# The last step of a recurrence worked in two halves, without the split of h

## The edit

In the last step VectorE adds the bias in two halves of 256 columns; ScalarE takes tanh half by half and makes no hT_hi; TensorE turns each half by two transposes, each half into a PSUM bank of its own (`HB[1]` for the first, `HB[0]` for the second); VectorE makes no hT_lo and adds each turned half to x1_f; SyncE stores each half (128 KB) once it is there. The other 127 steps are as before.

```diff
+        def half_of(h):
+            return slice(h * D // 2, (h + 1) * D // 2)
+        def last_turned(h):
+            return HB[1 - h][:, half_of(h)]
...
 sync
-                for s in range(0, G, 1 if last else G):
+                for s in range(0, G - 1 if last else G, 1 if last else G):
...
+                if last:
+                    rows = out[:, TIME - 1, :].rearrange("(c p) b -> p c b", p=P)
+                    for h in range(2):
+                        sp.wait_ge(out_ready, TIME + h)
+                        sp.dma_start(rows[:, 2 * h:2 * h + 2], x1_f[par][:, 2 * h:2 * h + 2, G - 1]).then_inc(stored[par], DMA)
...
-            sp.wait_ge(stored[1], DMA * (GROUPS // 2 - 1 + G))
+            sp.wait_ge(stored[1], DMA * (GROUPS // 2 - 1 + G + 1))
 scalar
+                    if last and s == G - 1:
+                        for h in range(2):
+                            act.wait_ge(zsum_ready, t + 1 + h)
+                            nc.scalar.activation(h_f[:, half_of(h)], z_f[:, half_of(h)], ACT.Tanh).then_inc(h_ready, 1)
+                        continue
 vector
+                    if last and s == G - 1:
+                        for h in range(2):
+                            nc.vector.tensor_tensor(z_f[:, half_of(h)], ZB[s % 2][:, half_of(h)], b_rows[:, half_of(h)], ALU.add)\
+                              .then_inc(zsum_ready, 1)
+                        for h in range(2):
+                            dve.wait_ge(ht_done, t + 1 + h)
+                            end = x1_f[par][:, 2 * h:2 * h + 2, s, :]
+                            nc.vector.tensor_tensor(end, last_turned(h).rearrange("p (c b) -> p c b", c=2), end, ALU.add)\
+                              .then_inc(out_ready, 1)
+                        continue
 tensor
+                    if end:
+                        for h in range(2):
+                            pe.wait_ge(h_ready, t + 1 + h)
+                            for k in range(2 * h, 2 * h + 2):
+                                mm = nc.tensor.transpose(HB[1 - h][:, bass.ts(k, P)], h_f[:, bass.ts(k, P)], ident[:])
+                            mm.then_inc(ht_done, 1)
+                        continue
...
-                    if end:
-                        continue
```

## The program it belongs to

```python
def _L1_cond_ref(x, h0, Wx, Wh, b):
    xW = jnp.einsum('ntd,dh->tnh', x, Wx) + b
    def step(h, xw_t):
        h_next = jnp.tanh(h @ Wh + xw_t)
        return (h_next, h_next)
    _, hs = jax.lax.scan(step, h0, xW)
    return jnp.swapaxes(hs, 0, 1)
x = x + _L0_cond_ref(x, cond_1024[:, None, :], ...)   # a convolution, projections and a decaying state
x = x + _L1_cond_ref(x, cond_1024, L1_cond_Wx, L1_cond_Wh, L1_cond_b)
```

## Where the time went without the edit

| what | value |
|---|---|
| time, median of 3 runs | 1171.95 us (1171.51 to 1173.2) |
| the profiled execution | 1172.83 us |
| its span in the profile | 1171.0 us, granted TensorE clock 0.999 |
| busy: PE, DVE, ACT, POOL | 99%, 59%, 48%, 30% |
| chain that ended last | PE 95%, DVE 2%, DMA 2% |
| stores of the last group | 4 of 256 KB, 2.2 us each from issue to landing |

### One profiled run, no edit

How to read it: one execution, slowest core, us unless ns; L and a number is a source line. 1 busy time by engine, 2 the same in 40 slices (tenths; PEclk the granted TensorE clock), 3 DMA queues, 4 the chain that set the end, 5 groups by cost and what they waited for, 6 DMA issues and landing times.

```text
span 1171.0 us, 16169 instructions
## 1 busy us (share of the span) xinstructions
PE 1156.6 (99%) x6000; PEld 964.9 (82%) x6000; DVE 693.5 (59%) x1110; ACT 566.9 (48%) x836; POOL 351.9 (30%) x202
## 2 busy tenths in 40 slices
PE   8999999999999999999999999999999999999997
PEld 8899999975888888888888888888888888888886
DVE  6667776666555556556555655555556555555553
ACT  3555666575445354445354545445353545454431
POOL 4300005023133333333333333333333333333330
PEclk9999999999999999999999999999999999999999
DMA  9998787612022222222222222222222222222202
GB/s 280 301 308 276 254 258 244 215 37 81 1 72 95 89 85 90 72 72 72 72 72 72 72 72 72 72 86 92 86 89 77 72 72 72 72 72 72 72 36 72
DMA packets 73762, 130.13 MB, mean 111 GB/s; under 512 B 3904, under 2 KB 32064, under 8 KB 73728
## 3 DMA queue, kind: packets, MB, share of 16 engines
q1 hardware_dynamic: 73728, 129.65, 34.8%
HBM read 96.08 MB, written 33.55 MB: 111 GB/s over the span
## 4 chain that ended last, share of the span: by engine, by line
PE 95%; DVE 2%; DMA 2%; issue 0%; POOL 0%; ACT 0%; POOLq 0%; SPq 0%; DVEq 0%
PE bank L867 10%; PE bank L875 10%; PE bank L876 10%; PE bank L861 10%; PE bank L879 10%; PE bank L860 10%; PE bank L776 8%; PE bank L915 5%; PE bank L793 5%; PE bank L836 3%; PE bank L842 3%; PE bank L850 2%; PE bank L851 2%; PE bank L811 2%; PE bank L808 2%; PE bank L809 2%
## 5 line engine op out<-in xcount | busy, mean ns | idle before, releaser
L409 POOL TENSOR_TENSOR x_lo<-x_f,x_hi 128x512 fp32r<-128x512 f32 x128 | 161.8, 1294 | 588.3 <-ACT x_hi L504 588.3
L531 ACT ACTIVATE h_f<-z_f 128x512 f32<-128x512 f32 x128 | 80.9, 632 | 296.9 <-DVE z_f L717 296.9
L875 PE MATMUL bank<-wh_hi,hT_hi 128*128 128x512 f32 x512 | 200.8, 392 | 0.0
L876 PE MATMUL bank<-wh_lo,hT_hi 128*128 128x512 f32 x512 | 199.9, 390 | 0.0
L861 PE MATMUL bank<-wx_lo,x_hi 128*128 128x512 f32 x512 | 199.7, 390 | 0.0
L860 PE MATMUL bank<-wx_hi,x_hi 128*128 128x512 f32 x512 | 199.6, 390 | 0.0
L726 DVE TENSOR_TENSOR hT_lo<-bank,hT_hi 128x512 fp32r<-128x512 f32 x128 | 88.6, 692 | 186.7 <-ACT hT_hi L535 186.7
L717 DVE TENSOR_TENSOR z_f<-bank,b_rows 128x512 f32<-128x512 f32 x128 | 88.6, 692 | 132.3 <-PE bank L879 129.2
L403 POOL TENSOR_TENSOR x_lo<-x_f,x_hi 128x2048 fp32r<-128x2048 f32 x32 | 147.8, 4617 | 1.2 <-PE bank L776 1.1
L867 PE MATMUL bank<-wx_hi,x_lo 128*128 128x512 f32 x512 | 144.8, 404 | 0.4 <-POOL x_lo L409 0.4
L776 PE MATMUL bank<-ring 128*128 128x128 f32 x1024 | 136.0, 277 | 4.6 <-DMA ring<-x_rev 3.2
(11 more groups left out here) (90 smaller groups left out, 1631.8 us busy)
## 6 DMA issues: line engine op xcount, KB each, us to landing
ring<-x_rev SPq DMA_DIRECT2D x64, 512.0 KB, 5.1
x_f<-x_dtb SPq DMA_DIRECT2D x32, 1024.0 KB, 8.3
out<-x_f SPq DMA_DIRECT2D x31, 1024.0 KB, 5.6
ring<-hankel SPq DMA_DIRECT2D x44, 512.0 KB, 4.0
ring<-hankel SPq DMA_DIRECT2D x20, 128.0 KB, 4.8
wx_f<-Wx SPq DMA_DIRECT2D x1, 1024.0 KB, 8.4
wh_f<-Wh SPq DMA_DIRECT2D x1, 1024.0 KB, 8.5
out<-x_f SPq DMA_DIRECT2D x4, 256.0 KB, 2.2
```

What stands on the lines that cost most here:

```text
L409: nc.gpsimd.tensor_tensor(x1_lo[:, c], x1_f[par][:, c], f(x1_hi[:, c]), ALU.subtract)\
L531: nc.scalar.activation(h_f[:], z_f[:], ACT.Tanh).then_inc(h_ready, 1)
L875: nc.tensor.matmul(z, hT_hi[:, k], wh_hi[:, k], start=False, stop=False)
L876: nc.tensor.matmul(z, hT_hi[:, k], wh_lo[:, k], start=False, stop=False)
```

## Timing with the edit

Change in run time: -0.17%.

| | time, median of 20 runs | range |
|---|---|---|
| before | 1172.43 us | 1171.25 to 1174.38 |
| changed | 1170.70 us | 1169.35 to 1172.68 |

The ratio is 0.9983, with a 95% interval of 0.9977 to 0.9989. The medians lie 1.73 us apart (their quotient is 0.9985); by the ratio, which is an estimate of its own, the gain is 2.0 us, with an interval of 1.3 to 2.7 us. Both are under 0.2%. The profiled execution took 1169.82 us, with a span of 1168.0 us and a granted clock of 0.999.

The account below looks back on a forecast made before the run. TensorE bounds the kernel nearly everywhere, but a serial chain bounds its end. Savings of 1.77 us there (1.23 from links, about 0.5 from halving) and 0.2 from the store make about 2.0: 1170.0 us, 8 in 10 between 1169.0 and 1171.3.

Parts of the forecast that it names:

- Two links come out, worth 1.23 us: Last step: without hT_hi and hT_lo the output sum, whose inputs are there by 1166.5 us, starts about 1.23 us sooner.
- Halving the stages gives about 0.5 us: Last step's chain: half-size operations overlap, output sum ending at 2.24 us against 4.01; about 0.5 of 1.77 us saved.
- The smaller store gives about 0.2 us: End of the span: the second store moves half the bytes, most of 2.2 us probably fixed; 0.2 us counted.
- The first store's issue should be over when the second is wanted: SyncE, last step: the first half's store is issued near 1.87 us, its issue over before the second's is wanted.
- Nothing ahead of the last step changes: All before the last step: unchanged, so no effect larger than about 2.0 us (0.17%) is expected.
- The level, 1170.0 us: Whole kernel: the expected time after the change, 1171.95 - 2.0 = 1170.0 us.
- The feared way to the slower side: Two stores collide and shifted instruction streams move earlier steps: near 1173 us; chance 0.04 for slower by over 0.2%.

## Afterwards

### Why the prediction was right

The kernel's median fell by 1.7 us, from 1172.43 to 1170.70 us (ratio 0.9983, 0.9977 to 0.9989). The forecast was 2.0 us off the median, to 1170.0 us, and a change within 0.2% as the likeliest. **The main cause:** the end of the span is one serial chain behind TensorE's last product, and the change shortens that chain by 2.02 us, from 6.62 to 4.60 us: two operations that the output doesn't need (the last step's hT_hi and hT_lo) no longer stand ahead of the output sum, the stages that are left overlap in halves, and the last store is half as large. The "tail" in the table is this chain, from the start of the last bias sum to the end of the span, in one trace of each kernel. Spans are given to 0.1 us, so its last two columns are known to 0.05 us.

| kernel | bias sum's start to output sum's end | from there to the span's end | tail |
|---|---|---|---|
| before | 4.01 us | 2.61 us | 6.62 us |
| both operations left out, whole | 2.79 | 2.68 | 5.47 |
| all work kept, output sum first | 2.79 | 2.70 | 5.49 |
| halves, both operations kept | 3.22 | 2.29 | 5.51 |
| changed, but one store | 2.16 | 2.60 | 4.76 |
| changed | 2.17 | 2.43 | 4.60 |

1. **Two links come out, worth 1.23 us.** Right. With hT_hi and hT_lo alone left out, the output sum ended 1.22 us sooner and the tail was 1.15 us shorter. What cost the time was where the output sum stood, behind hT_lo, and not the work: with both operations kept and the output sum put ahead of them, the tail was 5.49 us, against 5.47 with both left out.

2. **Halving the stages gives about 0.5 us.** The right kind, a little small. On top of the operations left out it gave 2.79 - 2.17 = 0.62 us. One size in the sum was off. VectorE's 256 columns took 0.42 us where a line through a 64-partition operation of another kind said 0.46. So the two bias halves were done 0.76 us after the first began, where 0.85 was taken. (The 0.85 is less than twice 0.46, so it holds an overlap of the two of 0.07 us, which the prediction doesn't name; it measured 0.08.) Tanh's 0.42 and the two transposes' 0.45 us were as forecast. The forecast of 2.24 us up to the output sum's end came out as 2.17. The prediction followed the second half through every stage; the chain in the trace goes through the first half up to its transposes and then through both output sums. The two paths are nearly equally long: the second half's transposes ended at 1165.10 us, and the second output sum began near 1165.15, so it waited for VectorE and not for them. For VectorE's fp32 tensor_tensor the Trainium skill, "VectorE: DVE Perf Modes", section "The TRN2 errata — SBUF-src ops pay a fixed extra latency per instruction", gives (N + 151)/0.96 ns, an estimate of 691 ns for 512 columns and 424 ns for 256; the trace agrees, with 690 ns, and 414 to 425 ns, for sums that read one operand from PSUM.

3. **The smaller store gives about 0.2 us.** Right in size, as far as one run of each shows: with one store instead of two the tail was 4.76 us against 4.60. The landing took 1.8 to 1.9 us for 128 KB and 2.2 us for 256 KB. A line through these leaves 1.4 to 1.6 us, an estimate, that doesn't go with the bytes. The Trainium skill, "DMA: Bandwidth & Descriptors", section "Anatomy of one DMA", puts about 2.0 us of fixed cost on the software-driven path, which GpSimd issues, and adds the bytes over 436 GB/s; the stores here are issued by SyncE. By its rate 128 KB less are, as an estimate, 0.30 us less; the trace agrees roughly, with a landing 0.3 to 0.4 us sooner.

4. **The first store's issue should be over when the second is wanted.** This step missed, by a hair. The first issue began at 1165.26 us, when it was forecast to, and took 0.37 us, up to 1165.63; the second output sum had ended at 1165.57. The second issue began near 1165.68, 0.1 us after the sum, where the gap is 0.02 to 0.03 us elsewhere; it also took 475 ns instead of 372. With both operations kept, in halves, the sums were 0.66 us apart, both issues took 373 ns, and the end followed 2.29 us after the last sum, against 2.43. So of the 0.32 us that the half-size store could give (2.61 - 2.29), 0.18 was kept (2.61 - 2.43), each difference known to 0.1 us by the rounding of the spans.

5. **Nothing ahead of the last step changes.** As far as the change goes, yes. From the start of the recurrence's first tanh to that of the last but one it was 860.8 us before and 860.7 changed. But the two profiled executions differ by 3.0 us in span, of which 0.8 had arisen ahead of the first tanh. Whoever read the gain off two spans would have made it 3 us.

6. **The level, 1170.0 us, was 0.7 too low.** The change of 1.95 us was forecast from a median of 1171.95 us. Over 20 runs the same kernel had 1172.43, which is 0.5 of the 0.7; the rest is the gain between the medians, 1.73 against 1.95. The interval on the gain, 1.3 to 2.7 us, holds the forecast's 1.95 and the tail's 2.02 alike, so the times can't tell whether the gain fell short.

The feared way to the slower side (two stores in each other's way, shifted instruction streams) cost about 0.14 us, by the late and longer second issue, and nothing that the runs show beyond it.

It isn't separable by times alone which half of the change did more: left out alone, order alone and halves alone had ratios of 0.9987, 0.9989 and 0.9988, with intervals of about 0.001 on either side. The tails separate them. Left out alone is worth 1.15 us, halves alone 1.11, and both 2.02, mostly because leaving out the two halved operations brings the output sum forward by 1.05 us, and the two whole ones by 1.22.

### What to carry to other kernels

Behind the last large product the span ends in a serial chain, and there each operation on it counts in full, even on engines that are half idle in the rest. Ask of each of them whether the output needs it: one that it doesn't need can be dropped, or left in and put behind the issue of the last store, which gave the same 1.1 us here. Halving such a chain of four or five stages gives another part, but is paid for with the fixed cost of each stage, and differences of 0.1% are better read from the tail of a trace than from the spans.

### What the runs showed of the hardware

A long wait of TensorE in the first 30 us was followed by a lower granted clock. The waits of TensorE in the first 45 us, in the kernel with only the order changed:

```profile
engine line waited for: us in total, times, longest us
PE bank L784 <- DMA ring<-x_rev: 2.3, 6, 0.7
PE bank L784 <- DVE ring L569: 2.2, 1, 2.2
...
```

And the same kernel in stretches of 2 us (us, busy of PE, PEld, DVE, ACT and POOL, granted clock, DMA share, GB/s):

```profile
8.00:10.00 2.00, 1.65 (x15) 1.45 (x13) 1.23 (x5) 0.46 (x3) 0.67 (x2) 1.00 1.03 343
10.00:12.00 2.00, 0.20 (x1) 0.23 (x2) 1.87 (x5) 1.93 (x5) 0.77 (x2) 0.94 1.05 333
12.00:14.00 2.00, 2.00 (x10) 2.00 (x11) 1.91 (x4) 0.40 (x2) 0.84 (x2) 0.50 0.99 326
14.00:16.00 2.00, 2.00 (x15) 2.00 (x14) 0.78 (x2) 0.88 (x2) 0.95 (x1) 0.70 0.02 6
16.00:18.00 2.00, 2.00 (x20) 2.00 (x19) 1.29 (x3) 0.58 (x1) 0.00 (x0) 1.00 0.70 184
```

The changed kernel in the same stretches, where the longest wait on VectorE was 1.4 us:

```profile
10.00:12.00 2.00, 0.73 (x6) 0.76 (x7) 1.76 (x6) 1.91 (x5) 1.01 (x1) 1.00 1.06 312
12.00:14.00 2.00, 2.00 (x20) 2.00 (x19) 1.87 (x4) 0.88 (x2) 0.85 (x1) 1.00 1.07 321
```

At a granted clock of 0.50, which is 1.2 GHz, TensorE did 10 products in 2 us, at 1.00, which is 2.4 GHz, 20. The same followed a wait of 2.0 us in the changed kernel with one store and one of 2.9 us with the operations left out; where no wait in this part was over 1.5 us (before, changed, halves alone) the clock stayed at 1.00 there. The recurrence's first tanh began at 299.6 to 299.9 us in the three kernels with the dip and at 297.5 to 299.2 in the three without. This part of the program is the same in all six, so the dip may be a source of some of the 3 us by which runs of one kernel differ; it was seen in one profile of each and not tested. By the record it is a small part. Of the 25 executions of the kernel before that were taken beside the experiments, the ten with a mean granted clock of 0.997 or 0.998 took 1173.2 us in the mean, and the fifteen with 0.999 or 1.000 took 1172.7; and the slowest execution of the kernel with only the order changed, 1174.19 us, had a clock of 1.000. Where most of the 3 us comes from stays open.
